# First attention of a three-block decoder: which engine multiplies the exponentials by one over their row sum

### Which function is being tuned?

```python
# x: (4, 256, 128), ctx: (4, 512, 128), all float32
def attn(x):                                   # block 1, 8 heads of 128, causal
    q, k, v = x @ wq, x @ wk, x @ wv
    s = rope(q) @ rope(k).T / 128  (+ causal mask)
    p = softmax(s)                             # exp(s - max) / sum
    return (p @ v) @ wo
x = layernorm(x + attn(x))
x = layernorm(x + cross_attn(layernorm(x), layernorm(ctx)))   # 16 heads of 64, 512 keys, rope on keys
x = layernorm(x + ffn(x))                      # 16-head causal attention, then 8 experts, top 2
```

### Which lines change?

The two multiplications of each head's exponentials by the reciprocal of their row sum leave DVE's list and enter ACT's list as activations with a per-row scale. In ACT's list they stand right behind the copy of the transposed probabilities and ahead of the casts and copies of the same step. The reciprocal stays where it was on DVE, behind the rotation. Semaphores and buffers are the same.

```diff
@@ ACT, in step k of AH + 3 @@
                     act.wait_ge(a_PT, u + 1)
                     wait(act, a_PV, u - 1)
                     act.copy(pT[:, u % 2, :], PS[:, PT, 0:3 * P]).then_inc(a_pT, 1)
+                u = k - 2
+                if 0 <= u < AH:
+                    act.wait_ge(p_zero, 1)
+                    act.wait_ge(a_rden, u + 1)
+                    wait(act, a_PT, u - 1)
+                    for i in range(2):
+                        cols = slice(S * i, S + P * i)
+                        act.activation(prob[:, u % 2, cols], PS[:, SB + u % 2, cols], ACT.Identity, bias=zero[:],
+                                       scale=rden[:, u % 2, i:i + 1]).then_inc(a_prob, 1)
                 if aw_step(k) is not None:
                     split_aw(aw_step(k))
                 if k == 4:
@@ DVE, in step k of AH + 3 @@
                 if 0 <= u < AH:
                     dve.wait_ge(a_exp, 2 * u + 2)
                     dve.reciprocal(rden[:, u % 2, :], den[:, u % 2, :]).then_inc(a_rden, 1)
-                    dve.wait_ge(a_rden, u + 1)
-                    wait(dve, a_PT, u - 1)
-                    for i in range(2):
-                        cols = slice(S * i, S + P * i)
-                        dve.tensor_scalar(prob[:, u % 2, cols], PS[:, SB + u % 2, cols], rden[:, u % 2, i:i + 1],
-                                          None, ALU.mult).then_inc(a_prob, 1)
                 if k in (1, 4):
                     dve.wait_ge(a_wvhi, k // 4 + 1)
                     dve.tensor_tensor(wvo_lo[:], bank(WV), wvo_hi[:].bitcast(F32), ALU.subtract).then_inc(a_wvlo, 1)
```

### What does the profiler show before the change?

How to read it: one execution, slowest core, us unless ns; L and a number is a source line. 1 busy time by engine, 2 the same in 40 slices (tenths; PEclk the granted TensorE clock), 3 DMA queues, 4 the chain that set the end, 5 groups by cost and what they waited for, 6 DMA issues and landing times.

```text
span 156.8 us, 2735 instructions; the slowest of 8 cores (155.2 to 156.8 us)
## 1 busy us (share of the span) xinstructions
PE 136.3 (87%) x954; PEld 100.2 (64%) x954; DVE 105.0 (67%) x218; ACT 82.5 (53%) x204; POOL 84.8 (54%) x81
## 2 busy tenths in 40 slices
PE   6545969999997769899999999999899889799990
PEld 2133948998786457567567667666374666399990
DVE  0387199999879780658945968997549996343122
ACT  3127737776875534756254456220168984556550
POOL 2026466999999898499998666893400000120001
PEclk9996599999999987999999999999999999999999
DMA  3899992000000299930000000000000000000000
GB/s 71 235 286 321 308 313 94 6 2 0 0 4 0 65 275 295 302 142 2 0 0 0 4 0 0 4 0 0 0 0 6 2 0 4 0 0 0 0 4 17
DMA packets 4925, 10.83 MB, mean 69 GB/s; under 512 B 808, under 2 KB 1840, under 8 KB 4912
## 3 DMA queue, kind: packets, MB, share of 16 engines
q1 hardware_dynamic: 4624, 10.45, 21.4%
q10 hardware_dynamic: 288, 0.21, 0.8%
HBM read 10.59 MB, written 0.07 MB: 68 GB/s over the span
## 4 chain that ended last, share of the span: by engine, by line
PE 34%; POOL 24%; DVE 17%; issue 16%; ACT 4%; DMA 4%; POOLq 0%; SPq 0%; DVEq 0%; ACTq 0%
PE PS L549 7%; PE PS L516 6%; POOL krot L1155 4%; DMA arena_a<-in_a_w 4%; POOL arena_a L1174 3%; POOL krot L1151 3%; POOL xs L1204 3%; DVE arena_a L945 3%; PE PS L581 2%; POOL xw_lo L1186 2%; POOL k_term L1146 2%; PE PS L532 2%; PE PS L621 2%; PE PS L504 2%; DVE f_st L1025 2%
## 5 line engine op out<-in xcount | busy, mean ns | idle before, releaser
L992 DVE TENSOR_SCALAR arena_x<-arena_x 128x1024 f32<-128x1024 f32 x16 | 18.4, 1164 | 13.7 <-ACT arena_x L815 13.6
L1204 POOL TENSOR_TENSOR xs<-arena_x 128x512 f32<-128x512 f32 x14 | 18.1, 1297 | 8.2 <-DVE arena_x L992 8.2
L815 ACT ACTIVATE arena_x<-PS 128x1024 f32<-128x1024 f32 x16 | 15.5, 1024 | 9.5 <-PE PS L516 9.5
L1174 POOL TENSOR_TENSOR arena_a<-arena_a 128x512 f32<-128x512 f32 x8 | 11.2, 1399 | 13.3 <-DVE arena_a L945 13.3
L516 PE MATMUL PS<-qS,kS 64*128 64x256 f32 x128 | 16.0, 389 | 0.0
L549 PE MATMUL PS<-arena_x,xv 128*64 128x256 f32 x128 | 15.5, 384 | 0.4 <-DVE v_sb L1005 0.4
L1002 DVE RECIPROCAL xrd<-PS 128x256 f32<-128x256 f32 x8 | 14.0, 1749 | 0.9 <-PE PS L532 0.9
L516 PEld LDWEIGHTS PS<-qS,kS 64*128 64x128 f32 x128 | 11.7, 186 | 3.3 <-issue 1.8
L97 PE MATMUL PS<-idle 128*128 128x512 bf16 x40 | 11.7, 442 | 1.3 <-POOL idle L1161 1.3
L549 PEld LDWEIGHTS PS<-arena_x,xv 128*64 128x64 f32 x128 | 9.0, 136 | 6.1 <-issue 2.8
L225 POOL TENSOR_TENSOR ln_r<-ln_r,half 128x1 f32<-128x1 f32 x1 | 0.6, 558 | 21.5 <-DVE ln_r L220 21.5
(11 more groups left out here) (181 smaller groups left out, 347.9 us busy)
## 6 DMA issues: line engine op xcount, KB each, us to landing
arena_a<-in_experts SPq DMA_DIRECT2D x8, 514.0 KB, 9.8
arena_a<-in_a_w SPq DMA_DIRECT2D x4, 256.0 KB, 8.2
arena_a<-in_a_wvo SPq DMA_DIRECT2D x2, 512.0 KB, 9.2
arena_x<-in_x_w SPq DMA_DIRECT2D x4, 256.0 KB, 10.2
xwq<-in_x_w SPq DMA_DIRECT2D x1, 512.0 KB
x_wo<-in_x_wo SPq DMA_DIRECT2D x1, 512.0 KB
f_wqk<-in_f_wqk SPq DMA_DIRECT2D x1, 512.0 KB
arena_a<-in_a_rope SPq DMA_DIRECT2D x1, 256.0 KB, 6.4
```

The lines of the kernel that those rows point to most:

```text
L815: act.activation(xp[:, k % 2, :, 2 * j:2 * j + 2, :].rearrange("p i t n -> p i (t n)"), PS[:, SB + 2 * j:SB + 2 * j + 2, :], ACT.Exp, scal ...
L992: dve.tensor_scalar(p, p, CLIP_LO, CLIP_HI, ALU.max, ALU.min).then_inc(x_clip, 1)
L1174: pool.tensor_tensor(rot[:, k % 2, 0, :], rot[:, k % 2, 0, :], rot[:, k % 2, 1, :], ALU.add)\
L1204: pool.tensor_tensor(xs2[:, j], p[:, :, 0, :], p[:, :, 1, :], ALU.add).then_inc(x_s2, 1)
```

### How long did it take before?

| what | value |
|---|---|
| median of 3 runs | 158.97 us (158.68 to 159.51) |
| the profiled execution's own time | 158.67 us |
| its span in the profile, slowest core | 156.8 us (all cores 155.2 to 156.8) |
| PE / DVE / ACT / POOL busy | 87% / 67% / 53% / 54% of the span |
| the chain of waits by engine | PE 34%, POOL 24%, DVE 17%, issue 16%, ACT 4%, DMA 4% |

### What was expected?

DVE and POOL were taken to hold the first attention's path in turns; 0.4 us wait, 0.7 us pair and 0.4 us backlog made DVE's subtraction 1.0 us late, so 158.97 became 160.0 us, range 158.8 to 161.6 us.

### Did it help?

The edit cost 0.87% of the run time.

| | before | with the change |
|---|---|---|
| median | 159.05 us (10 runs) | 160.25 us (10 runs) |
| ratio, 95% interval | | 1.0087 [1.0058, 1.0115]: slower by 0.9% |
| the profiled execution's own time | 158.67 us | 159.96 us |
| its span, slowest core; mean of the 8 cores | 156.8 us; 155.8 us | 158.2 us; 156.7 us |
| DVE / ACT busy, slowest core | 105.0 / 82.5 us | 100.4 / 88.0 us |

In some executions the cores of one die show a lower granted clock and the kernel takes longer (up to 174.54 us before and 170.41 us with the change); the ratios here leave these out.

What follows compares the result with a forecast made beforehand.

Steps and rivals of the forecast that it cites:

- POOL and DVE are nearly tied at the end: First attention, at the layer norm at 52.85 us: POOL waits only 0.40 us for DVE, so delaying either moves the second attention.
- POOL has no slack to win a delay back: First attention: after its next sum comes about 1.0 us late, POOL cannot recover that time.
- The pair takes 0.7 us on ACT: Two added activations per head, estimated at 0.7 us from the 0.34 us of a 128x128 exponential.
- 0.4 us of wait for the reciprocal in step 4: ACT's next cast, begun at 29.75 us, would wait 0.4 us because DVE's reciprocal ends at 30.17 us.
- 0.4 us of backlog: Some 0.4 us carried over from step 3, where ACT has four casts and copies behind the pair.
- the subtraction 1.0 us late: DVE's subtraction in step 4, run at 30.86 us before, waits for ACT's cast ending near 31.9 us.
- POOL's next sum 1.0 us late: After DVE's late subtraction, the next maxima and rotation follow it, delaying POOL's next sum by about 1.0 us.
- DVE's saved time is used up by waits for exponentials: Later steps: the time saved on DVE goes into waiting for exponentials that start behind ACT's longer list.
- The sum of 1.0 us: Whole kernel: plus 1.0 us, from 158.97 to 160.0 us, with ACT's 1.21 us idle time absorbing only part.
- The strongest way to the other side: ACT's idle time hides the pair, 0.66 us comes off POOL's wait for DVE at 26.55 us; 158.3 us.

### Why the prediction of 160.0 us came out right, and which of its terms did not

Forecast was a loss of 1.0 us in the stage of the first attention, 160.0 us; measured were 160.25 us, a ratio of 1.0087 [1.0058, 1.0115] to the kernel before, and 1.05 us in that stage by the trace.

**The main cause.** ACT works through one ordered list, and the scaling pair takes 0.81 us of it per head, ahead of casts and copies on which DVE, POOL and PE depend. The stage, measured from POOL's sum for head 2 to its first layer-norm operation, grew from 30.41 to 31.46 us. Its last wait is the same in both kernels: POOL waits for DVE (0.40 us before, 0.61 us with the change), and DVE for PE's product of head 7 with the values, which hangs on the reciprocal of head 7. The 1.05 us divide there:

- 0.83 us ahead of the reciprocal of head 7 (25.42 us before, 26.25 us). It stands in DVE's list behind the first two key products of the second attention, and the first of these ended 0.83 us late. Two delays reach that product at the same time. POOL's arm: the pair delays ACT's cast of the weights `wvo_hi` in step 4, DVE's subtraction that reads it comes 0.81 us late, and with it POOL's sums; the product runs only when POOL's operation beside it ends. DVE's arm: in step 7 ACT makes the probabilities of head 5 and copies values behind them, PE waits for both (its transposes started 0.67 us late, its product with the values 0.86 us), and head 7's scores stand behind those in PE's list. Its maxima came 0.95 us late; by the runs that have only one of the two causes, 0.46 us is from this and 0.50 us from DVE's late subtraction in step 4.
- 0.22 us behind it. ACT's pair (0.81 us from start to start, DVE's took 0.66 us) stands on the path to PE's last product: PE's transposes of head 7 began 1.20 us after the reciprocal instead of 0.98 us. From the reciprocal to the end of the stage it took 5.21 us where ACT scaled head 7, and 4.99 us where DVE did.

With ACT scaling heads 0 to 3 only, the reciprocal of head 7 came at 26.24 us, as late as with all eight, and the stage took 31.24 us: POOL's arm alone is enough for the 0.83 us. To make that arm right alone does not give it back. With the cast of `wvo_hi` ahead of the pair DVE's subtraction was on time again; with the order of POOL and DVE in step 9 set right as well (by one small copy on POOL), the stage took 30.99 us, 0.47 us less. The other 0.58 us are the late heads': the maxima of head 7 still came 0.46 us late (22.92 for 22.46 us) and its reciprocal 0.35 us, and 0.22 us lie behind it. So the shares of the two arms depend on which is taken away first.

Point by point:

- *POOL and DVE are nearly tied at the end, a delay of either moves the second attention, and POOL has no slack to win a delay back.* Right. POOL was 0.82 us late in step 9 in the kernel with heads 0 to 3 on ACT, and the stage 0.83 us longer. The delay did not pass on by POOL's own end, since POOL was done before DVE in both kernels, but through the DVE product that has to wait for POOL's operation.
- *The pair takes 0.7 us on ACT.* 0.81 us from start to start: 0.56 and 0.45 us for the two, which overlap. The estimate went by an exponential that reads one operand per partition; the pair reads two. The Trainium skill, "ScalarE: Activation LUTs", section "What ACT_TABLE_LOAD costs", gives about 93 ns more for each such operand, and 93 ns of overlap; an estimate from its formula is 0.88 us for the pair here. The trace shows 0.81 us for the pair, which reads PSUM, and 0.89 us for two activations of the same shapes that read SBUF.
- *0.4 us of wait for the reciprocal in step 4.* This term failed: it was added to the backlog, and the two overlap. With the change ACT began the pair straight behind its copy (30.23 us, then 30.64 us), since ACT was late itself and the reciprocal was there at 30.56 us. What delays the cast is backlog (0.49 us until the pair starts) and the pair's own 0.81 us. The wait that counts lies in step 2, to which no time was given: ACT stood 1.95 us for the reciprocal of head 0, and its next key copy began 0.38 us late (2.08 for 1.70 us). With the wait put into the kernel before by itself that copy was on time and the stage stayed at 30.40 us; with the work by itself the copy was on time too, the subtraction came 0.51 us late instead of 0.81 us, and the stage took 30.92 us.
- *0.4 us of backlog, the subtraction 1.0 us late, POOL's next sum 1.0 us late.* Measured were 0.49 us, 0.81 us and 0.81 us.
- *DVE's saved time is used up by waits for exponentials.* Right: DVE's wait for them was 1.78 us for head 6, 0.98 us before. This side, to which no time was given, reached the same DVE product as late as POOL's arm did.
- *The sum of 1.0 us.* It was drawn on POOL's arm, which brought 0.81 to 0.83 us; the 0.22 us at the end, by ACT's pair on the way to PE's last product, were not in it. That 1.0 us came so near to 1.05 us is in part luck: one term too large and one left out nearly cancel.
- *The strongest way to the other side, 158.3 us.* Its first half took place: POOL's 1.46 us wait ahead of the third sum shrank to 0.67 us. The next two operations gave it all back, by waits of 0.69 and 0.21 us for casts of ACT.

What the prediction did not see is that the two arms also meet inside DVE's and POOL's instructions. With the casts moved ahead of the pair, from which a stage of 30.8 us instead of 31.46 us was expected, the stage became 0.52 us longer, since POOL's subtraction for `xw_lo` began 0.12 us ahead of DVE's key product, and that took 1.71 us instead of 0.69 us. One copy of 0.29 us on POOL turned their order round and shortened the stage from 31.98 to 30.99 us.

### What carries over to other kernels?

Moving an operation to an engine with a lower busy share pays only if nothing that others wait for stands behind it in that engine's list: look at the list in the very step, not at 53% of the span. A wait put into that list can cost nothing by itself and still cost time together with the work behind it (here in step 2). Where two engines meet at the end of a stage, price the change on both, follow each back to what it waited for, and see whether an instruction of one is held up by one of the other: then even the arm that is done first can set the time. When DVE and POOL both work on SBUF tiles, check in the rows which began first at each meeting; 0.2 us there was worth 1.0 us here.

### What did the runs show of the hardware?

DVE's product with two SBUF inputs and POOL's two-input operations do not overlap. The one that came second took longer by roughly what the first had left: on DVE 1.71 us instead of 0.69 us, on POOL 1.73 us instead of 1.28 us. A DVE product that arrived while POOL was in the tail of one operation went next, ahead of POOL's following one: it ended 0.54 to 0.59 us after the first, whether it had come 0.1 or 0.6 us before that one's end, and POOL's following operation took 1.73 to 1.77 us. The Trainium skill, "SBUF — State Buffer", section "SBUF: two separate sides", says that the two engines share a port pair as an exclusive lock, held for a whole instruction by whichever starts first; the trace agrees, with the numbers above. DVE's rotation, which reads one input from PSUM, took 0.68 to 0.69 us in all 16 instances (core 5 before, core 0 with the change), most of them beside a busy POOL.

TensorE's clock made some cores lose more than the stage lengths above say. With the casts ahead of the pair PE sat idle for 1.99 us ahead of the transposes of head 7 (with the change 0.98 us). On one of eight cores in one such kernel (both casts ahead), on four in another (`wvo_hi` ahead) and on five in a third (both casts ahead, and a copy on POOL in a gap), the granted clock then fell from the full level, 2.4 GHz, to the half, 1.2 GHz (windows of core 7, both casts first; behind the span are the busy times of PE, PE's weight load, DVE, ACT and POOL, then the granted clock, DMA share and GB/s):

```profile
50.00:51.00 1.00, 0.00 (x0) 0.00 (x0) 1.00 (x3) 0.77 (x2) 1.00 (x1) 1.00 0.00 0
51.00:52.00 1.00, 0.80 (x5) 0.80 (x6) 0.97 (x2) 1.00 (x4) 1.00 (x2) 0.71 0.00 0
52.00:53.00 1.00, 1.00 (x7) 1.00 (x6) 1.00 (x1) 0.49 (x2) 0.87 (x1) 0.50 0.00 0
```

That core's stage took 33.57 us, 1.6 us more than its neighbours' 31.98 us. With both casts ahead and the small copy one operation earlier on POOL, which set the order of POOL and DVE right, PE's idle time was 0.99 us again, and the clock fell on none of the eight cores within the stage. With ACT scaling heads 4 to 7 only, an idle time of 1.80 to 1.86 us at the same place left it full on all eight.
